# Sandwich layer on one core: residual addition to VectorE, two separate roots and a shorter distance in the experts stage; clears and folds of the attention stage put where first needed

## The diff under test

In the experts stage, VectorE adds the residual rows and copies the row numbers (slot 17, between `stats_a` and `affine`); POOL keeps the roots and the scatter. The roots are two separate steps: norm a of quad q in slot 8, norm b in slot 13, each as 128x4 operations with buffers of their own. The scatter stands in slot 17 instead of 21, `affine` in 11 instead of 13, `stats_b` in 12 instead of 15. ACT does each normalisation in two halves of two tiles, in two steps, behind the relu of the step. The ring of rows has six buffers instead of seven.

In the attention stage, the clears are split into four large pieces in steps -11, -6, -4 and 1, each with a count of its own that the copies of k and the loads of v wait for, and a piece of three small ones in step 9. The gate columns stand in step 12, `fold_gate` in step 15 (TensorE) and 16 (VectorE), `residual_base` in 24, `split_biases` in 28. The constant `half_neg` has four columns instead of eight.

```diff
@@ attention, SP: load of v
                 if j < 2:
-                    sp.wait_ge(S["cleared"], 2)
+                    sp.wait_ge(S["cleared"], 2 * j + 2)
@@ attention, TensorE
-            fold_gate()
             for s in range(FIRST, LAST):
+                if s == 15:
+                    fold_gate()
@@ attention, ACT
             def copy_k(j):
-                if j == 0:
-                    act.wait_ge(S["cleared"], 1)
+                if j < 2:
+                    act.wait_ge(S["cleared"], 2 * j + 1)
@@ attention, VectorE
-            def clear():
-                dve.memset(kz[:, 0, :, :, :], 0.0)
-                dve.memset(kz[:, 1, :, :, :], 0.0).then_inc(S["cleared"], 1)
+            def clear(piece):
+                if piece in (0, 2):
+                    dve.memset(kz[:, piece // 2, :, :, :], 0.0).then_inc(S["cleared"], 1)
+                else:
+                    dve.memset(vbd[:, piece // 2, :, :, :], 0.0).then_inc(S["cleared"], 1)
+
+            def clear_small():
                 dve.memset(w["bias_parts"][:, :], 0.0)
                 dve.memset(cum[:, :], 0.0)
-                dve.memset(cum_h[:, :], 0.0)
-                dve.memset(vbd[:, 0, :, :, :], 0.0)
-                dve.memset(vbd[:, 1, :, :, :], 0.0).then_inc(S["cleared"], 1)
-                dve.wait_ge(S["cleared"], 2)
+                dve.memset(cum_h[:, :], 0.0).then_inc(S["cleared"], 1)
+                dve.wait_ge(S["cleared"], 5)
...
                 for j in due(s, -11):
                     b_stats(j)
-                    if j == 0:
-                        clear()
-                        fold_gate()
-                        residual_base()
-                        split_biases()
+                for piece in range(4):
+                    if s == (-11, -6, -4, 1)[piece]:
+                        clear(piece)
+                if s == 9:
+                    clear_small()
+                if s == 12:
+                    fold_gate_columns()
+                if s == 16:
+                    fold_gate()
+                if s == 24:
+                    residual_base()
+                if s == 28:
+                    split_biases()
@@ experts
-    RINGS = 7
+    RINGS = 6
...
-        FIRST, LAST = 0, TILES + 24
+        FIRST, LAST = 0, TILES + 20
@@ experts, ACT
             for s in range(FIRST, LAST):
                 for t in tile(s, 0):
                     copy_yT(t)
-                for q, i in piece(s, 9):
-                    norm_a(q, i)
                 for t in tile(s, 1):
                     relu(t)
-                for q, i in piece(s, 17):
-                    norm_b(q, i)
+                for half in range(2):
+                    for q in due(s, 9 + half):
+                        norm_a(q, half)
+                    for q in due(s, 15 + half):
+                        norm_b(q, half)
@@ experts, VectorE
+            def add_x1(q):
+                dve.wait_ge(S["z_out_ready"], q + 1)
+                if q >= 2:
+                    dve.wait_ge(S[f"out_scattered{q % 2}"], 64 * (q // 2))
+                dve.tensor_copy(tokens[:, q % 2, :], rows[:, q % RINGS, :, 2 * D].bitcast(I32)).then_inc(S["res_ready"], 1)
+                dve.tensor_tensor(res[:, q % 2, :, :], z_out[:, q % 2, :, :], rows[:, q % RINGS, :, D:2 * D], ALU.add)\
+                   .then_inc(S["res_ready"], 1)
 
             for s in range(FIRST, LAST):
                 for q in due(s, 6):
                     stats_a(q)
-                for q in due(s, 13):
+                for q in due(s, 17):
+                    add_x1(q)
+                for q in due(s, 11):
                     affine(q)
-                for q in due(s, 15):
+                for q in due(s, 12):
                     stats_b(q)
@@ experts, POOL
+            def root(n, s_var, s_out, s_used, q):
+                pool.wait_ge(s_var, q + 1)
+                if q >= 1:
+                    pool.wait_ge(s_used, q)
+                pool.tensor_tensor(rstd[n][:, :], vare[n][:, :], half_neg[:, :], ALU.pow).then_inc(s_out, 1)
+                pool.wait_ge(s_out, 2 * q + 1)
+                pool.tensor_tensor(shift[n][:, :], nmean[n][:, :], rstd[n][:, :], ALU.mult).then_inc(s_out, 1)
...
             for s in range(FIRST, LAST):
-                if s % 4 == 0 and 0 <= s // 4 - 2 < QUADS + 2:
-                    roots(s // 4 - 2)
-                for q in due(s, 21):
-                    add_x1(q)
+                for q in due(s, 8):
+                    root(0, S["variance_a"], S["roots_a"], S["zn_ready"], q)
+                for q in due(s, 13):
+                    root(1, S["variance_b"], S["roots_b"], S["z_out_ready"], q)
+                for q in due(s, 17):
                     scatter(q)
```

More of the change, by code:

```diff
@@ L813, in f_rstd @@
                     pool.wait_ge(s_xn, f)
-                pool.tensor_tensor(rstd[:, :], vare[:, :], half_neg[:, 0:4], ALU.pow).then_inc(s_frstd, 1)
+                pool.tensor_tensor(rstd[:, :], vare[:, :], half_neg[:, :], ALU.pow).then_inc(s_frstd, 1)
             def f_u(f):
@@ L861, in t_rstd @@
                     pool.wait_ge(s_x1, t)
-                pool.tensor_tensor(trstd[:, :], tvare[:, :], half_neg[:, 0:4], ALU.pow).then_inc(s_trstd, 1)
+                pool.tensor_tensor(trstd[:, :], tvare[:, :], half_neg[:, :], ALU.pow).then_inc(s_trstd, 1)
             def step(g):
@@ L1427, in place, with fold_gate_columns @@
                 dve.sem_inc(S["dest_ready"], 1)
-            def fold_gate():
+            def fold_gate_columns():
                 scale, shift = w["norm1"][:, 0:1], w["norm1"][:, 1:2]
@@ L1435, in fold_gate @@
                 dve.tensor_copy(gap_cols[:, :], gap[:, :].broadcast_to([P, P])).then_inc(S["gap_chain"], 1)
+            def fold_gate():
+                scale = w["norm1"][:, 0:1]
                 dve.wait_ge(S["gate_summed"], 1)
@@ L1575, in root @@
                     pool.wait_ge(s_used, j)
-                pool.tensor_tensor(out[:, :], var_eps[:, :], half_neg[:, 0:4], ALU.pow).then_inc(s_out, 1)
+                pool.tensor_tensor(out[:, :], var_eps[:, :], half_neg[:, :], ALU.pow).then_inc(s_out, 1)
                 pool.wait_ge(s_out, 2 * j + 1)
@@ L1647, in experts @@
         mv_b = sb("d_mv_b", [P, 4, 2])
[L1648 to L1651, removed]
+        vare = [sb(f"d_vare_{c}", [P, 4]) for c in "ab"]
+        nmean = [sb(f"d_nmean_{c}", [P, 4]) for c in "ab"]
+        rstd = [sb(f"d_rstd_{c}", [P, 4]) for c in "ab"]
+        shift = [sb(f"d_shift_{c}", [P, 4]) for c in "ab"]
         names = """w1_loaded0 w1_loaded1 w1_loaded2 w1_loaded3 y_transposed yT_copied hidden_summed
-            hidden_ready expert_summed stats_a variance_a stats_b variance_b roots zn_ready zg_ready z_ready z_out_ready
+            hidden_ready expert_summed stats_a variance_a stats_b variance_b roots_a roots_b zn_ready zg_ready z_ready z_out_ready
             res_ready out_scattered0 out_scattered1"""
@@ L1775, in relu, with norm_a, norm_b @@
                    .then_inc(S["hidden_ready"], 1)
-            def norm_a(q, i):
-                if i == 0:
-                    act.wait_ge(S["roots"], 2 * (q + 1))
+            def norm_a(q, half):
+                if half == 0:
+                    act.wait_ge(S["roots_a"], 2 * (q + 1))
                     if q >= 2:
                         act.wait_ge(S["zg_ready"], q - 1)
-                a = act.activation(zn[:, q % 2, i, :], ps_f[q % 4][:, i * D:(i + 1) * D], ACT.Identity,
-                                   bias=shift[:, q % 2, i:i + 1], scale=rstd[:, q % 2, i:i + 1])
-                if i == 3:
+                for i in (2 * half, 2 * half + 1):
+                    a = act.activation(zn[:, q % 2, i, :], ps_f[q % 4][:, i * D:(i + 1) * D], ACT.Identity,
+                                       bias=shift[0][:, i:i + 1], scale=rstd[0][:, i:i + 1])
+                if half == 1:
                     a.then_inc(S["zn_ready"], 1)
-            def norm_b(q, i):
-                if i == 0:
-                    act.wait_ge(S["roots"], 2 * (q + 3))
+            def norm_b(q, half):
+                if half == 0:
+                    act.wait_ge(S["roots_b"], 2 * (q + 1))
                     if q >= 2:
                         act.wait_ge(S["res_ready"], 2 * (q - 1))
-                a = act.activation(z_out[:, q % 2, i, :], z[:, q % 2, i, :], ACT.Identity,
-                                   bias=shift[:, q % 2, 4 + i:5 + i], scale=rstd[:, q % 2, 4 + i:5 + i])
-                if i == 3:
+                for i in (2 * half, 2 * half + 1):
+                    a = act.activation(z_out[:, q % 2, i, :], z[:, q % 2, i, :], ACT.Identity,
+                                       bias=shift[1][:, i:i + 1], scale=rstd[1][:, i:i + 1])
+                if half == 1:
                     a.then_inc(S["z_out_ready"], 1)
@@ L1843, in stats_b @@
                 dve.wait_ge(S["z_ready"], q + 1)
[L1844 to L1845 removed]
```

(6 more changed lines are left out.)

33 lines of the change are left out of this document (6 added, 27 removed).

## What the kernel has to compute

```python
x1  = x  + mamba(layernorm(x))             # in-projection, conv, SiLU, scan over 1024 positions, gate, out-projection
out = x1 + layer(layernorm(x1))            # one transformer layer, below

def layer(x):                              # x: S x B x 128
    y = layer_norm(x + mha(x), g1, be1)    # 4 heads of 32
    e = argmax(y @ Wg.T)                   # one expert of 8 for each row
    f = relu(y @ W1[e] + b1[e]) @ W2[e] + b2[e]      # 128 -> 512 -> 128
    return layer_norm(y + f, g2, be2)
```

## Baseline

| what | value |
|---|---|
| median of 3 runs | 1428.22 us (1427.39 to 1431.31) |
| profiled execution | 1417.69 us |
| its span | 1416.0 us |
| its mean granted TensorE clock | 0.921 |
| PE busy in the span | 1166.6 us, 82% |
| DVE busy | 1054.1 us, 74% |
| ACT busy | 1015.6 us, 72% |
| POOL busy | 1023.5 us, 72% |

### One profiled run, no edit

The page is one execution under the profiler, slowest core; times in us unless marked ns, Lnnn a source line. Parts: engine busy times, 40 slices in busy tenths (PEclk is TensorE's granted clock), DMA queues, the critical chain, the costliest instruction groups (busy, mean ns, idle before and its releaser), DMA issues. The chain is left out here.

```text
span 1416.0 us, 29274 instructions
## 1 busy us (share of the span) xinstructions
PE 1166.6 (82%) x8861; PEld 974.4 (69%) x8861; DVE 1054.1 (74%) x2136; ACT 1015.6 (72%) x2005; POOL 1023.5 (72%) x847
## 2 busy tenths in 40 slices
PE   6698899898898898898898988457898863988850
PEld 2587787787787787787787777335665643988850
DVE  2698998899899899998989999455776661455550
ACT  3989988989889889889889888046876611556551
POOL 6598888889789888888888898422565571278776
PEclk9899999999999999999999999768999866999985
DMA  2322333323323333333322323117454333555520
GB/s 69 91 93 86 105 93 89 101 83 99 104 79 93 100 88 96 97 90 90 97 81 94 97 90 106 44 47 206 112 137 118 108 105 130 187 183 177 177 79 22
DMA packets 153862, 146.68 MB, mean 104 GB/s; under 512 B 46608, under 2 KB 105682, under 8 KB 153742
## 3 DMA queue, kind: packets, MB, share of 16 engines
q1 hardware_dynamic: 147934, 131.48, 30.9%
q0 software_dynamic: 5808, 13.81, 2.7%
HBM read 103.65 MB, written 23.24 MB: 90 GB/s over the span
## 5 line engine op out<-in xcount | busy, mean ns | idle before, releaser
L842 POOL TENSOR_TENSOR cm<-hbuf,crep 128x1024 f32<-128x1024 f32 x256 | 604.9, 2370 | 121.9 <-DVE hbuf L714 116.5
L714 DVE TENSOR_TENSOR_SCAN hbuf<-abuf,hstate,bank 128x512 f32<-128x512 f32 x512 | 614.2, 1260 | 58.2 <-PE bank L391 37.6
L596 ACT ACTIVATE abuf<-delta,aneg 128x512 f32<-128x512 f32 x512 | 337.1, 712 | 70.3 <-DVE hbuf L714 70.3
L414 PE MATMUL bank<-ident,cm 128*128 128x128 f32 x2048 | 255.8, 273 | 2.6 <-POOL cm L842 2.6
L414 PEld LDWEIGHTS bank<-ident,cm 128*128 128x128 f32 x2048 | 230.2, 142 | 3.3 <-POOL cm L842 3.3
L607 ACT ACTIVATE ub<-uT,bT 128x256 f32<-128x256 f32 x512 | 216.9, 495 | 0.3
L394 PE MATMUL bank<-ident,ub 128*128 128x128 f32 x1024 | 141.7, 279 | 24.8 <-ACT ub L607 19.4
L391 PEld LDWEIGHTS bank<-bdiag,uT 128*128 128x128 f32 x1024 | 138.2, 208 | 30.9 <-issue 17.8
L394 PEld LDWEIGHTS bank<-ident,ub 128*128 128x128 f32 x1024 | 117.2, 143 | 53.3 <-DVE hbuf L714 20.9
L391 PE MATMUL bank<-bdiag,uT 128*128 128x128 f32 x1024 | 143.3, 296 | 7.8 <-DVE hbuf L714 7.8
L311 PE MATMUL bank<-xnT,w_tap 128*128 128x512 f32 x256 | 124.8, 605 | 1.0 <-ACT halo L524 1.0
(11 more groups left out here) (225 smaller groups left out, 2043.6 us busy)
## 6 DMA issues: line engine op xcount, KB each, us to landing
crep<-c_rows SPq DMA_DIRECT2D x256, 256.0 KB, 3.2
w_of_tile<-w SPq DMA_DIRECT2D x72, 256.0 KB, 2.3
rows<-routed SPq DMA_DIRECT2D x72, 128.5 KB, 2.5
xin<-in_x SPq DMA_DIRECT2D x16, 256.0 KB, 3.7
xres<-in_x SPq DMA_DIRECT2D x16, 256.0 KB, 3.8
x_rows<-x1t SPq DMA_DIRECT2D x64, 64.0 KB, 2.1
xg<-x_rows SPq DMA_DIRECT2D x16, 256.0 KB, 3.0
v_rows<-vs SPq DMA_DIRECT2D x16, 256.0 KB
```

The costliest lines, as they stand in the source:

```text
L414: mm = pe.matmul(ps_y[j // 2][:, (j % 2 * CH + c) * P:(j % 2 * CH + c + 1) * P], cm[:, n % CM_RING, c, j * P:(j + 1) * P], ident[:, :], is ...
L596: e = act.activation(abuf[:, n % RING, c, :], delta[:, parity(g), c, :], ACT.Exp, scale=aneg[:, c, n:n + 1])
L714: dve.tensor_tensor_scan(hbuf[:, n % RING, c, :], abuf[:, n % RING, c, :], ps_bx[n % 2 * CH + c][:, :], hstate[:, bass.ds(g * (NST * CH) + ...
L842: pool.tensor_tensor(cm[:, n % CM_RING, :, :], hbuf[:, n % RING, :, :], c, ALU.mult).then_inc(s_cm, 1)
```

## Expected

The prediction took a pause after each burst of indirect DMAs, not POOL time, to hold back the experts stage, with POOL alone setting the tail. From 1417.69, -3.5 - 12.7 + 3.2 gave 1404.7; plus 10.5 for the median, 1415, range 1396 to 1423.

## Timing with the edit

The edit saved 1.2% of the run time.

The changed kernel takes 1409.16 us (median of 6 runs, 1397.58 to 1417.79) against 1427.09 us for the kernel before (6 runs): a ratio of 0.9876, with a 95% interval of 0.9828 to 0.9924. In a second series, with more runs, it was 1407.94 us (12 runs) against 1416.6 us (29 runs, 1403.31 to 1430.89): 0.9957, 0.9920 to 0.9993. A ratio takes in the runs within 1.5% of their kernel's fastest, so it is not quite the quotient of the medians. The changed kernel is faster in both series, by 18 us in the first and by 6 (the ratio) to 9 us (the medians) in the second; 1415 had been forecast. The median of the kernel before moves by 11 us between the four series of this case, of which the later three ran on three different chips, so the stages have to be read from the traces.

A forecast was written before the change was run, and what follows sets the result against it.

The forecast's parts named there:

- The tail: Experts stage, TensorE's end to the last scatter: 27.5 us instead of 40.2, a gain of 12.7 (bounds 26.4 and 29).
- The pause: Experts stage: a pause of TensorE follows each burst of indirect DMAs, 14 bursts of 1.85 us each (bounds 1.4 and 2.3).
- The term +3.2: Experts stage, change in total pause: 14 x 1.85 - 22.7 = +3.2 us (bounds -3.1 to +9.5).
- 1346.9 us for TensorE's end without pauses: Experts stage before the change: TensorE would end at 1346.9 without pauses, against 1369.6, a loss of 22.7 us.
- POOL was the bound: Rival, experts stage: the pause goes with POOL's load, TensorE ends 15 to 22.7 us earlier, median 1389 to 1397; chance 0.17.
- slower: Rival, experts stage: the burst's pause grows to 3.5 us, time 1438; it decides from 2.75 a burst; chance 0.11.
- Attention, front: Start of the attention stage: `turn_x(0)` no longer stands behind `fold_gate` and starts 6.9 us earlier.
- Attention, later: Attention stage, work moved from the front between VectorE's instructions: 3.3 us given back (bounds 0.5 and 5.4).
- `split_biases` ... I take 3.3: Attention stage, step 28: `split_biases`, 3.7 us, stands ahead of a reduction without a wait; 3.3 us taken for all inserts.
- the upper bound of 5.4: Attention stage: at most 5.4 us given back, if all inserts but the small clears return in full.
- if attention's end doesn't move by more than a microsecond: Sign of being wrong, for an attention stage forecast 3.5 us shorter (-6.3 to -1.5).
- -3.5 - 12.7 + 3.2: Sum for the whole kernel: attention -3.5, tail -12.7, pause +3.2, giving -13.0 us against the profiled execution.

The follow-up runs named there:

- the quarter burst: The changed kernel with only the first of each quad's four indirect DMAs in the experts stage: 156.8 us from ACT's first copy to TensorE's end, against 180.0 to 181.0.

## Afterwards

### Why the prediction was right, and where it was not

The forecast was faster by 13 us, and both series agree on faster (by 18 and by 6 to 9); by its own steps it stands so:

- *The tail*, 27.5 forecast, 28.0 measured: right, in all traces of the changed kernel. Its slow indirect DMAs, 1.42, 1.31 and 1.37 instead of 0.97, start each while one of VectorE's two-input operations runs; two that such an operation followed took 0.97 and 0.98. The inference of the Trainium skill ("SBUF — State Buffer", section "Who interferes with whom") that this would not hinder descriptors has three more rows against it. That it matters which of the two starts first the prediction did not see. Its parts were further off than its sum: the first scatter starts 2.0 us behind TensorE's end where 0.9 had been counted, and the slow DMAs cost 1.2 us instead of 0.4; the gaps ahead of the scatters, 0.6 and 0.3 instead of 0.9, make up for most of it.
- *The pause*, 14 bursts of 1.85 forecast, 1.66 to 1.73 measured, with the quarter burst as the base, and 156.8 us for the stage without pauses; the prediction's 1346.9 us for TensorE's end without pauses is 157.0 behind ACT's first copy. The mechanism was right as far as it goes, a pause that follows the burst and not POOL's load; what makes the pause is not shown. The term +3.2 was too large: it is 0 to 1.3. The rival "POOL was the bound" fell with the first window after. (The limit of 2.75 us a burst in the rival "slower" is 38.9 / 14 = 2.78; nothing hangs on it.)
- *Attention, front*: 6.9 us forecast, 6.9 measured.
- *Attention, later*: here the step "`split_biases` ... I take 3.3" failed. The time between the scatters of groups 0 and 2 grew by 2.3 to 5.5 us, near the forecast, but this is not where it ends. The late reduction leaves TensorE without work for some 4 us, the granted clock falls to 0.50, and four groups lose 6.9 us together: the front's whole gain, and more than the upper bound of 5.4. The bound had counted VectorE's own time, 3.7 us for `split_biases` where 4.8 to 4.9 were measured, and nothing for the clock behind TensorE's gap. By the prediction's own sign of being wrong, "if attention's end doesn't move by more than a microsecond", this part was wrong.
- *Bursts in attention* stood in none of the steps: with them the last five groups take about 54 or 62 to 66 us. That alone is 10.7 of the 20 us by which the first profile looked better, about as much as the experts stage and its tail.

So the sum, -3.5 - 12.7 + 3.2, came close partly by luck: one term was too good by about 3.5 and another too bad by about 2.5. By the stages the change is worth 11 to 12 us, all at the end, and the two series lie on either side of that. What remains open: the attention part alone was slower by 0.15 to 0.8% of the time, about 2 to 11 us, of which the table explains nothing beyond zero; the time behind group 15 was longer by 3 to 6 us in its trace than in those of the kernel before, and no run looked into that. What chooses between the two paces with bursts is open too, and between a pause and nearly none behind three DMAs in a row, and whether TensorE itself stands or only its signal comes late within a burst: the ends of matmuls are modelled. Mamba's 916 to 923 us came with either kernel.

### What to carry to other kernels

A stretch of VectorE work that is put "where there is no hurry" can cost more than its own length, by the gap that it leaves in TensorE's work and by the clock with it: here 4.8 to 4.9 us cost 6.9. Put it where its engine already waits; there the front's time, 70.1 and 70.4 us to group 6, was no longer than the longest with the biases late (67.9 to 70.4). Four indirect DMAs in a row held up ACT, which waits for TensorE and has nothing to do with them: count such a row as a stall, and part its DMAs, even where POOL has room. In a list that is worked off in order a slot of its own does not part them; other work or a wait between them does. And when one program's stage differs by 14 us between two executions, a single pair of profiles decides nothing about an edit of 4 us: run parts alone, and repeat the unchanged kernel.

### What the runs showed of the hardware

Each burst of four indirect DMAs by GpSimd (5.0 us) cost 1.7 us of a stage in which GpSimd is no bound (1.3 in the one trace with the addition on GpSimd); three in a row and the fourth 1.9 us later cost 0.6 to 1.0 on the mean of 14 quads (165.4 to 170.3 us for the stage), and a single one a quad nothing that can be seen (100.00 of 100 us busy). An indirect DMA that started into a 128x512 operation of VectorE with both inputs in SBUF, with 0.15 us or more of it left, took 1.1 to 1.5 us in 160 cases of 165; none of the other 789 took over 1.06. TensorE's granted clock fell to 0.50 with a gap of 3.8 to 4.8 us in its work and stayed there for 7 to 11 us behind it, in seven traces of eight with that gap's cause, and at that place in none of five without it. A cast of VectorE of 8x640 values took 1.59 to 1.70 us beside an addition of GpSimd and 0.48 without.
